# Reordering the engines' steps in the dense stage of a four-layer graph network

## The diff under test

On TensorE both transposes of a step are issued ahead of both products; before, a product stood between them. On VectorE the first layer's scaling has lag 2 in place of 3, the lag of its factors, and stands behind the first layer's moments; the sum of the two layers and the second layer's scaling come right behind the factors. On ScalarE the rectifier of the input comes third instead of last. Every instruction and its tiles are as before.

```diff
-            flow(pe, [(1, first), (4, turn), (4, second), (0, input_turn)], slots=SL)
+            flow(pe, [(0, input_turn), (4, turn), (1, first), (4, second)], slots=SL)
...
-            flow(dve, [(2, factors, NCH + 3), (3, scale(0)), (6, scale(1)), (7, add), (1, moments(0)), (4, moments(1))],
+            flow(dve, [(2, factors, NCH + 3), (7, add), (6, scale(1)), (1, moments(0)), (2, scale(0)), (4, moments(1))],
                  slots=SL)
...
-            flow(act, [(4, gelu(0)), (7, gelu(1)), (4, turned), (2, normed(0)), (5, normed(1)), (7, store), (0, inputs)],
+            flow(act, [(4, gelu(0)), (7, gelu(1)), (0, inputs), (4, turned), (2, normed(0)), (5, normed(1)), (7, store)],
                  slots=SL)
```

## The computation

```python
h = jax.nn.gelu(layer_norm(h @ wc + bc, ln_g, ln_b), approximate=False)
h = h + jax.nn.gelu(layer_norm(h @ wr + br, lnr_g, lnr_b), approximate=False)
```

## Baseline

| | |
|---|---|
| median of three runs | 7434.54 us |
| profiled execution, its own time | 7434.85 us |
| its span | 7433.0 us |
| TensorE busy, whole span | 4022.1 us (54%) |
| VectorE busy, whole span | 5483.6 us (74%) |
| ScalarE busy, whole span | 3170.9 us (43%) |
| GpSimd busy, whole span | 4435.2 us (60%) |
| first load and last store of the dense stage | 2871.5 and 3584.4 us |

### One profiled run, no edit

How to read it: one execution, slowest core, us unless ns; L and a number is a source line. 1 busy time by engine, 2 the same in 40 slices (tenths; PEclk the granted TensorE clock), 3 DMA queues, 4 the chain that set the end, 5 groups by cost and what they waited for, 6 DMA issues and landing times. The chain is left out here.

```text
span 7433.0 us, 83618 instructions
## 1 busy us (share of the span) xinstructions
PE 4022.1 (54%) x13024; PEld 2378.1 (32%) x13024; DVE 5483.6 (74%) x16937; ACT 3170.9 (43%) x7568; POOL 4435.2 (60%) x4321
## 2 busy tenths in 40 slices
PE   0002666664666656777100689886887676773000
PEld 0001332332333334666100345673332343442000
DVE  4503898885777776767667899875887888887886
ACT  0002666663333334555445100123554666665555
POOL 2777777775777775555577100005663777774776
PEclk9999677776888886555555799757998667665555
DMA  6002555555433442111699100358885555554554
GB/s 186 3 1 40 100 97 99 100 98 77 89 85 85 85 85 46 38 38 38 98 117 124 22 5 1 89 158 115 157 155 117 114 114 116 114 114 110 164 173 134
DMA packets 905930, 687.04 MB, mean 92 GB/s; under 512 B 595425, under 2 KB 744702, under 8 KB 905180
## 3 DMA queue, kind: packets, MB, share of 16 engines
q1 hardware_dynamic: 517168, 403.39, 20.4%
q0 software_dynamic: 137984, 138.92, 18.9%
q10 hardware_dynamic: 250600, 143.02, 6.4%
HBM read 491.06 MB, written 227.24 MB: 97 GB/s over the span
## 5 line engine op out<-in xcount | busy, mean ns | idle before, releaser
L1793 POOL DMA_INDIRECT f_dg<-t_D,c_at x392 | 376.9, 962 | 1145.8 <-POOLq L179 948.6
L802 POOL DMA_INDIRECT b_xg<-t_H,c_at x784 | 829.2, 1058 | 287.9 <-issue 238.3
L802 POOL DMA_INDIRECT g_xg<-t_D,c_at x784 | 799.8, 1020 | 318.0 <-issue 238.3
L802 POOL DMA_INDIRECT a_xg<-t_XL,c_at x784 | 825.7, 1053 | 250.1 <-issue 238.6
L1141 POOL DMA_INDIRECT t_RANK<-m_place,m_at x392 | 384.3, 980 | 314.8 <-DMA m_place<-t_POS 214.4
L2181 POOL DMA_INDIRECT out<-n_yo,c_at x392 | 431.0, 1099 | 236.2 <-issue 116.0
L440 POOL DMA_INDIRECT t_XL<-su_pos,su_scatx x392 | 388.6, 991 | 245.9 <-DMA t_XL<-in_nodes 126.8
L1326 POOL DMA_INDIRECT l_d<-t_D,l_ix x392 | 397.8, 1015 | 182.1 <-issue 120.7
L938 ACT ACTIVATE a_hn<-a_xg,a_sm 128x64 f32<-128x64 f32 x784 | 269.8, 429 | 397.5 <-DVE a_sm L675 396.5
L1375 ACT ACTIVATE l_hn<-l_xs,l_sm 128x64 f32<-128x64 f32 x784 | 265.0, 426 | 290.7 <-DVE l_sm L675 222.5
L2160 ACT ACTIVATE n_h<-n_x,n_sm 128x64 f32<-128x64 f32 (+1 forms) x800 | 269.4, 426 | 210.0 <-DVE n_sm L675 210.0
(11 more groups left out here) (451 smaller groups left out, 13694.0 us busy)
## 6 DMA issues: line engine op xcount, KB each, us to landing
a_ends<-t_LAST SPq DMA_DIRECT2D x98, 256.0 KB
t_XSD<-a_xg SPq DMA_DIRECT2D x98, 256.0 KB
t_H<-a_oE ACTq DMA_DIRECT2D x98, 256.0 KB
b_ends<-t_LAST SPq DMA_DIRECT2D x98, 256.0 KB
l_xb<-t_XSD SPq DMA_DIRECT2D x49, 512.0 KB
f_rl<-t_REL SPq DMA_DIRECT2D x49, 512.0 KB
g_xb<-t_XSD SPq DMA_DIRECT2D x98, 256.0 KB
g_ends<-t_LAST SPq DMA_DIRECT2D x98, 256.0 KB
```

Of the source, the lines that this page charges most:

```text
L802: nc.gpsimd.indirect_dma_start(xg[k][:, j, i, :], None, table, bass.IndirectOffsetOnAxis(ap=C["at"][:, i, n * J + j:n * J + j + 1], axis=0 ...
L1793: nc.gpsimd.indirect_dma_start(dg[k][:, u, j, :], None, T["D2"], bass.IndirectOffsetOnAxis(ap=C["at"][:, 0, (2 * n + u) * J + j:(2 * n + u ...
```

## Measured

Run time went down by 1.8%.

The changed kernel took 7303.58 us, the median of 8 runs (7295.52 to 7309.41), against 7436.3 us before in the same rounds (8 runs, 7429.71 to 7446.34): a ratio of 0.982, 95% interval 0.9809 to 0.983. The saving is 132.7 us. The profiled execution took 7288.9 us (span 7287.1 us).

A forecast was written before the change was run, and what follows sets the result against it. The prediction took the dense stage to be bound by order, not an engine's work: a step falling from 7.08 to about 5.75 us saves 1.33 us, over some 98 steps 130 us, so 7434.5 - 130 = 7305 us, range 7280 to 7350.

The forecast's parts named there:

- The removed waits, 1.47 us a step: Dense stage: TensorE's waits for ScalarE's PSUM copies, 55.4 and 47.5 us in 70 steps before the two products, would be covered.
- TensorE alone would need about 5.6 us: Dense stage: with both turns issued first, TensorE by itself would need about 5.6 us a step.
- VectorE as the next limit, at 5.58 us: Dense stage: VectorE, running 5.58 us nearly without a pause through all of its step, would limit next.
- the forecast of 5.75 us: Dense stage: expected time of a step after the change, about 5.75 us where it took 7.08.
- The sum, 1.33 us by 98 steps, 130 us: Dense stage: 1.33 us saved a step over some 98 steps gives 130 us, other stages untouched.
- The ring of factors and norms, under 5 us: Dense stage: VectorE's factors of some 2.2 us and ScalarE's norms of 2.4 us make a ring under 5 us.
- The scaling of the first layer in the step of its factors: VectorE, dense stage: its wait for ScalarE's first four norms would be covered by sum, second scaling and moments; no term.
- ScalarE's early rectifier: ScalarE, dense stage: the rectifier comes before its copy and norms; no saving of its own was given.
- The way to the other side: Dense stage: three engines fall into one ring, a step of 7.3 us or more, kernel about 7460 us; slower had chance 0.04.

## Afterwards

### Why the prediction was right

The main cause: TensorE turned (transposed) a block and at once needed it back from ScalarE, which copies it out of PSUM, twice in a step of 7.09 us. The new order puts other matmuls between each turn and the product that uses it, and the step fell to 5.68 us; over 98 steps that is 138 us, and the dense stage went from 712.4 to 574.3 us. With the change of TensorE's list alone the stage took 588.3 us and the kernel 7318 us, so that one line carries nine tenths of it (124 of 138 us). The kernel took 7304 us; 7305 was predicted.

- **The removed waits, 1.47 us a step: the right mechanism, priced too low.** The first product waited 0.79 us and the second 0.68 us for ScalarE's copies. In the new kernel no product waits. A handoff costs more than the wait that the profile books: with the second product put back right behind its turn, it started 1.74 us after that turn did, where a turn without a wait frees the engine after 0.85. So the handoff cost 0.89 us, 0.68 of it the wait and the rest time of the last transpose, which is booked as busy. In a step of the kernel before, the two turns took 1.83 and 1.74 us, and the first product 0.16 us more than in the new order: the two handoffs cost 2.0 us a step, not 1.47.
- **TensorE alone would need about 5.6 us: wrong, it needs about 5.07.** The 5.62 us were its busy time by step, and busy time contains what a matmul is booked for behind its last start, when nothing follows it. The starts of the matmuls, where nothing is waited for, add up to about 5.07 us. The Trainium skill, Perfetto Trace Analysis, section Identifying the Most-Contended Engine, warns of this: matmul busy time says little of the room that is left, the share of weight loads says more. This case agrees: busy time fell from 553.7 to 505.5 us in the stage for the same 2352 matmuls, and the weight loads hardly moved, 449.8 to 445.9 us. By step the weight loads are 4.55 us, which is below the 5.07 too. The error did no harm: the prediction had VectorE's 5.58 us beside it as the next limit, and that alone gives the same sum. That the two stood so close was luck. TensorE's work does not set the new step: with a quarter of the input's transposes left out the kernel took 7305 us, the same.
- **VectorE as the next limit, at 5.58 us: right.** It was read as the time from the end of one idle wait through moments, factors, scalings, sum and moments again. The new step is 5.68 us, VectorE is busy 88% of it and waits 0.2 us a step, all of it for its own results. The 0.17 us by which the forecast of 5.75 us lay above VectorE's 5.58 was taken from no row; the measured step needed 0.10 of it. With its two additions of offsets left out (0.84 us a step) the kernel took 7278 us, so its work is on the path; but the step fell by 0.29 us only, to 5.39, as then TensorE waits 0.68 us a step for the GELU, ScalarE 0.53 for the factors and VectorE 0.30 for the second product. This points to a ring through the three engines, close below VectorE's limit; that it is this ring was argued from the waits and not tested. GpSimd's scatters, 5.12 us for a chunk in that kernel, lie close below again.
- **The sum, 1.33 us by 98 steps, 130 us: right, 1.41 us by 98 steps.** The stage gave 138 us in the profiled execution; the medians differ by 133. TensorE alone could have given 2.0; VectorE's limit stops the saving at 1.41. That this lies so near the 1.47 us of booked waits is a coincidence: the waits are too low a price of the handoffs, and VectorE cuts off the rest.
- **The ring of factors and norms, under 5 us: right, and not the limit.** From the start of the factors to the end of the norms it ran from 3207.62 to 3212.49, 4.87 us, against a mean step of 5.68.
- **The scaling of the first layer in the step of its factors: no effect seen**, as the sum assumed when it gave it no term. Alone it took 7438 us against 7441 before; with it taken out of the changed kernel the stage took 572.9 us against 574.3.
- **ScalarE's early rectifier** was given no term, and has a small one at most: the profiled stage is 15 us shorter with it (588.3 against 572.9, VectorE in its order of before in both), as the GELU then comes ahead of it and TensorE's second turn waits 0.42 us a step where it waited 0.63. The medians, 7318 and 7312 us, do not separate the two.
- **The way to the other side**, a ring through all engines of 7.3 us or more, did not come. ScalarE does wait for the second turn, 0.56 us in each step (39.0 us in 70), but it has the room: it is busy 4.2 of 5.68 us. If there is such a ring, the kernel with the lighter VectorE puts it near 5.4 us.

Two experiments missed their expectation. The kernel with the lighter VectorE was expected at 7245 to 7270 us and took 7278, since other waits came up at once, as told above. The other says the same as the main cause in another way. With only one handoff hidden, the second turn again directly ahead of its product, the kernel was expected at 7355 to 7380 us and took 7320, since 0.6 us of the handoff's 0.89 fit under VectorE's step of 5.68: at the lower clock level the step was 5.96 us, which is 5.07 and 0.89.

### What to carry to other kernels

Where an engine hands a result to another and needs it back in the same step, look at what stands between the two in its queue before you look at work: here an exchange of places in one list was worth 1.7% of the kernel. To size such a change, take the starts of TensorE's matmuls in a stretch without waits, not its busy time, and then walk each other engine's step from the end of one wait to the same instruction of the next step; the largest of these is where the gain stops. And once one handoff is hidden, the next is cheaper than its wait, for it is paid only as far as it exceeds the room under the new limit.

### What the runs showed of the hardware

The granted clock of TensorE stayed at 0.50, its 1.2 GHz level, from 3000 to 3400 us of the changed kernel, while the engine was busy 91% of that time and was at no time idle for more than 1.0 us before a matmul. With one turn directly ahead of its product, where it was busy 87% and waited 0.68 us in each step, the clock rose for short stretches to 1.00, its 2.4 GHz level: between 3200 and 3210 us eight matmuls of a product took 1.10 us where they took 1.97. Before it rose the engine had run 5.2 us without a pause, as it had in each of the steps before; before it fell it had been busy 6.2 of 10 us. With the lighter VectorE the mean was 0.58. What makes the difference these traces do not show. The Trainium skill, TensorE: Matmul & The Clock Gate, section What's actually happening, says that activity lifts the clock. The traces here agree with its two levels, but 91% busy did not lift it. While the clock was up, between 3200 and 3210 us, TensorE ran 48 matmuls, two steps in 10 us, and VectorE was busy 9.25 of them. Such stretches were few (the mean clock was 0.54 from 3000 to 3400 us), so the mean step of that kernel was 5.86 us, against 5.96 at the lower level.
